# Router scores through Exp and a reciprocal, a sixth expert down in three f32r passes, and no mask of the chosen experts

**Trace summary.** How to read it: one execution, slowest core, us unless ns; L and a number is a source line. 1 busy time by engine, 2 the same in 40 slices (tenths; PEclk the granted TensorE clock), 3 DMA queues, 4 the chain that set the end, 5 groups by cost and what they waited for, 6 DMA issues and landing times.

```text
span 221.0 us, 3044 instructions
## 1 busy us (share of the span) xinstructions
PE 213.1 (96%) x900; PEld 145.3 (66%) x900; DVE 183.2 (83%) x383; ACT 176.0 (80%) x299; POOL 54.3 (25%) x48
## 2 busy tenths in 40 slices
PE   8899999999989899999999999999999999999993
PEld 8676465485756667676766767677767855675762
DVE  3796979998899968988889878989789796993684
ACT  2896998948879688996899788996799747954872
POOL 0002063322450225321260225321260225100100
PEclk9999999999999999999999999999999999999999
DMA  6990064005500256002910256003810157004801
GB/s 193 320 331 9 13 254 156 0 1 191 202 0 0 72 155 246 0 0 89 320 64 0 54 170 248 3 0 89 317 63 3 54 119 299 0 3 124 317 25 70
DMA packets 10128, 25.27 MB, mean 114 GB/s; under 512 B 1408, under 2 KB 3456, under 8 KB 9984
## 3 DMA queue, kind: packets, MB, share of 16 engines
q1 hardware_dynamic: 9680, 24.81, 32.9%
q10 hardware_dynamic: 432, 0.27, 0.4%
HBM read 22.45 MB, written 2.62 MB: 113 GB/s over the span
## 4 chain that ended last, share of the span: by engine, by line
PE 37%; ACT 23%; DVE 15%; issue 9%; DMA 9%; POOL 3%; SPq 2%; DVEq 0%; POOLq 0%; ACTq 0%
ACT L276 7%; ACT gated_hi L369 6%; DMA gates<-gate_dram 5%; PE bank L1028 5%; PE bank L1074 5%; DMA gate_dram<-gate_T 4%; PE bank L925 4%; ACT bank L356 3%; PE bank L919 3%; PE bank L921 3%; PE bank L920 3%; PE bank L973 3%; POOL x_decay L486 3%; DVE scaled_cum L597 2%; DVE h_gated L689 2%
## 5 line engine op out<-in xcount | busy, mean ns | idle before, releaser
L919 PE MATMUL bank<-x_hi,w_hi 128*128 128x512 f32 x105 | 54.8, 522 | 0.0
L276 ACT ACT_TABLE_LOAD x39 | 50.0, 1283 | 1.4 <-PEq L1207 0.7
L689 DVE TENSOR_TENSOR h_gated<-bank,gates 128x512 f32<-128x512 f32 x56 | 37.3, 682 | 6.8 <-DMA gates<-gate_dram 4.2
L920 PE MATMUL bank<-x_hi,w_lo 128*128 128x512 f32 x105 | 41.1, 392 | 0.0
L921 PE MATMUL bank<-x_lo,w_hi 128*128 128x512 f32 x105 | 41.1, 391 | 0.0
L356 ACT ACTIVATE bank<-bank 128x512 f32<-128x512 f32 x56 | 32.4, 581 | 9.5 <-PE bank L921 8.7
L1028 PE MATMUL bank<-h_shared,w_down 128*128 128x512 f32 x64 | 30.0, 593 | 0.2 <-DVE h_shared L679 0.2
L1074 PE MATMUL bank<-h_gated,w_down 128*128 128x512 f32 x58 | 29.5, 595 | 0.4 <-DVE h_gated L689 0.4
L919 PEld LDWEIGHTS bank<-x_hi,w_hi 128*128 128x128 f32 x105 | 19.7, 188 | 12.8 <-issue 9.3
L920 PEld LDWEIGHTS bank<-x_hi,w_lo 128*128 128x128 f32 x105 | 19.8, 188 | 10.4 <-issue 7.7
L679 DVE SCALAR_TENSOR_TENSOR h_shared<-silu,bank 128x512 f32<-128x512 f32 x32 | 21.8, 680 | 4.2 <-ACT silu L345 3.9
(11 more groups left out here) (151 smaller groups left out, 385.1 us busy)
## 6 DMA issues: line engine op xcount, KB each, us to landing
gates<-gate_dram SPq DMA_DIRECT2D x32, 512.0 KB, 5.7
out_T<-out_sb SPq DMA_DIRECT2D x7, 256.0 KB, 2.0
x_all<-in_xT SPq DMA_DIRECT2D x1, 1280.0 KB, 9.8
u_in<-in_uD SPq DMA_DIRECT2D x8, 128.0 KB, 3.1
x_all<-in_xT SPq DMA_DIRECT2D x3, 256.0 KB, 4.1
w_raw<-in_r1T SPq DMA_DIRECT2D x1, 512.0 KB, 6.3
w_down<-in_r2T SPq DMA_DIRECT2D x1, 512.0 KB, 7.9
gate_dram<-gate_T SPq DMA_DIRECT2D x8, 64.0 KB
```

The source lines that it names most:

```text
L276: nc.scalar.preload_act_table_set(name)
L689: tt(h_gated[k % NH][:], UP[e][:], gates[g % 2][:, e * N:(e + 1) * N], ALU.mult).then_inc(h_gated_ready, 1)
L919: nc.tensor.matmul(out, w_hi[:, w, :], hi, start=True, stop=False)
L920: nc.tensor.matmul(out, w_lo[:, w, :], hi, start=False, stop=False)
```

**Timings so far.**

- time, median of 3 (us): 222.27 (221.84 to 222.94)
- profiled execution: its time, its span (us): 222.84, 221.0
- granted TensorE clock: 0.999
- TensorE busy: 213.1 us, 96%
- VectorE busy: 183.2 us, 83%
- ScalarE busy: 176.0 us, 80%
- GpSimd busy: 54.3 us, 25%
- table loads of ScalarE (L276): 39, 50.0 us, mean 1283 ns
- gated_hi (L369) on ScalarE: 35, mean 613 ns
- gated_lo (L705) on VectorE: 28, mean 682 ns

**Reference program.**

```python
s = sigmoid(router_in @ W_router.T)
sel_scores = s + router_bias
_, topk_idx = top_k(sel_scores, 2)
s_sel = take_along_axis(s, topk_idx, axis=1)
denom = sum(s_sel, axis=1, keepdims=True)
gates = where(denom > 1e-9, s_sel / (denom + 1e-9), 1 / 2)
for e in range(8):
    h = gelu(x_flat @ r_w1[e].T)
    routed_out = routed_out + h @ r_w2[e].T * gates_full[:, e:e + 1]
out = (shared_out + routed_out) / 4
```

**Patch.** The scores of groups 2 to 8 (g = 1 to 7) come from ScalarE as exp(-z), and VectorE adds 1 and takes the reciprocal. Exp sits in the same function table as Ln, so `inverses` needs no load of its own after it. Expert 1 joins `MIDDLE`: its down is three f32r passes, and GpSimd makes its low part, while VectorE makes that of the five others. The ups of experts 6 and 7, and what follows them, stand one down earlier on TensorE. `chosen` is gone; its two readers compare `above` with 2.0 themselves. Some buffers are shared.

```diff
-MIDDLE = (2, 3, 4, 5, 6)
+MIDDLE = (1, 2, 3, 4, 5, 6)
-GATE_STEPS = 13
-KEPT_STEP = 6
+FIRST_STEPS = 12
+GATE_STEPS = 14
+KEPT_STEP = 7
...
+        minus_cond = sb("minus_cond", [128, GROUPS])
...
-        hidden = sb("hidden", [128, N])
+        hidden = x_decay
...
+        def steps_behind(g):
+            return FIRST_STEPS + GATE_STEPS * (g - 1) if g else 0
...
-                nc.scalar.activation(score_rows[:], ROUTE[:, 0:S], ACT.Sigmoid, bias=route_cond[:, g:g + 1])\
-                    .then_inc(score_rows_ready, 1)
+                if g == 0:
+                    nc.scalar.activation(score_rows[:], ROUTE[:, 0:S], ACT.Sigmoid, bias=route_cond[:, 0:1])\
+                        .then_inc(score_rows_ready, 1)
+                else:
+                    nc.scalar.activation(score_rows[:], ROUTE[:, 0:S], ACT.Exp, scale=-1.0, bias=minus_cond[:, g:g + 1])\
+                        .then_inc(score_rows_ready, 1)
...
                 if g >= 1 and nxt:
-                    load_table("natural_log_exp_and_others")
                     inverses(g + 1)
...
                 if nxt:
-                    load_table("sigmoid_and_others")
+                    load_table("natural_log_exp_and_others")
                     scores(g + 1)
...
+            def sigmas(g):
+                link = gate_link(g, 0)
                 dve.wait_ge(score_ready, g + 1)
+                link(nc.vector.tensor_scalar(t8["risen"][:], sc, 1.0, None, ALU.add))
+                link(nc.vector.reciprocal(t8["sigma"][:], t8["risen"][:]))
+
+            def compare(g):
+                if g:
+                    sigmas(g)
...
             def count(g):
...
-                link(nc.vector.tensor_scalar(t8["chosen"][:], t8["above"][:], 2.0, None, ALU.is_lt))
-                link(tt(t8["kept"][:], t8["chosen"][:], sc, ALU.mult))
+                link(nc.vector.scalar_tensor_tensor(t8["kept"][:], t8["above"][:], 2.0, score_of(g), ALU.is_lt, ALU.mult))
...
-                link(tt(t8["even"][:], t8["chosen"][:], wide(t1["empty2"]), ALU.mult))
+                link(nc.vector.scalar_tensor_tensor(t8["even"][:], t8["above"][:], 2.0, wide(t1["empty2"]), ALU.is_lt, ALU.mult))
...
                 gated_low(g, 4)
+                gated_low(g, 5)
...
-                    if e == 2 and g >= 1:
+                    if e == 1 and g >= 1:
+                        up(g, 6)
                         up(g, 7)
...
                     expert_down(g, e)
-                    if e + 5 < (E if g == 0 else E - 1):
+                    if e + 5 < (E if g == 0 else E - 2):
                         up(g, e + 5)
```

More of the change, by code:

```diff
@@ L112, in build @@
         score = sb("score", [128, S])
-        t8 = {n: sb(n, [128, GB, E]) for n in ("biased", "above", "chosen", "kept", "even", "gate_a")}
+        t8 = {n: sb(n, [128, GB, E]) for n in ("risen", "sigma", "biased", "above", "kept", "even", "gate_a")}
         t1 = {n: sb(n, [128, GB]) for n in ("denom", "empty2", "divisor", "inv_denom")}
-        pairs = {n: sb(n, [128, GB, E, E]) for n in ("lead", "beaten")}
+        lead = sb("lead", [128, GB, E, E])
+        beaten = lead
         gate_cols = sb("gate_cols", [128, S])
@@ L328, in scores @@
                 if g == 0:
-                    act.wait_ge(route_cond_ready, 1)
+                    act.wait_ge(route_cond_ready, 2)
                 else:
                     act.wait_ge(score_ready, g)
-                nc.scalar.activation(score_rows[:], ROUTE[:, 0:S], ACT.Sigmoid, bias=route_cond[:, g:g + 1])\
-                    .then_inc(score_rows_ready, 1)
+                if g == 0:
[4 more added lines that the diff above has]
+                        .then_inc(score_rows_ready, 1)
             def split_x1(g):
@@ L470, in new_infos @@
                 else:
-                    pool.wait_ge(gate_step, GATE_STEPS * (g - 1) + KEPT_STEP)
+                    pool.wait_ge(gate_step, steps_behind(g - 1) + KEPT_STEP)
                 nc.gpsimd.tensor_tensor(new_info[:], inp_cand[:], inv_sum[:], ALU.mult).then_inc(new_info_ready, 1)
@@ L633, in link, with score_of @@
                     if wait:
-                        dve.wait_ge(gate_step, GATE_STEPS * g + done)
+                        dve.wait_ge(gate_step, steps_behind(g) + done)
                 return link
-            def compare(g):
+            def score_of(g):
+                return t8["sigma"][:] if g else sc
+            def sigmas(g):
                 link = gate_link(g, 0)
                 dve.wait_ge(score_ready, g + 1)
+                link(nc.vector.tensor_scalar(t8["risen"][:], sc, 1.0, None, ALU.add))
[3 more added lines that the diff above has]
+                    sigmas(g)
+                link = gate_link(g, 2 if g else 0)
                 if g == 0:
+                    dve.wait_ge(score_ready, 1)
                     dve.wait_ge(consts_loaded, 16)
-                link(tt(t8["biased"][:], sc, per_expert(route_bias), ALU.add))
+                link(tt(t8["biased"][:], score_of(g), per_expert(route_bias), ALU.add))
                 others = t8["biased"][:].unsqueeze(2).to_broadcast([128, GB, E, E])
                 own = t8["biased"][:].unsqueeze(3).to_broadcast([128, GB, E, E])
-                link(tt(pairs["lead"][:], others, own, ALU.subtract))
-                link(tt(pairs["beaten"][:], pairs["lead"][:], margin.unsqueeze(1).to_broadcast([128, GB, E, E]), ALU.is_ge))
+                link(tt(lead[:], others, own, ALU.subtract))
+                link(tt(beaten[:], lead[:], margin.unsqueeze(1).to_broadcast([128, GB, E, E]), ALU.is_ge))
             def count(g):
-                link = gate_link(g, 3)
-                link(nc.vector.tensor_reduce(t8["above"][:], pairs["beaten"][:], AX.X, ALU.add))
-                link(nc.vector.tensor_scalar(t8["chosen"][:], t8["above"][:], 2.0, None, ALU.is_lt))
-                link(tt(t8["kept"][:], t8["chosen"][:], sc, ALU.mult))
+                link = gate_link(g, 5 if g else 3)
+                link(nc.vector.tensor_reduce(t8["above"][:], beaten[:], AX.X, ALU.add))
+                link(nc.vector.scalar_tensor_tensor(t8["kept"][:], t8["above"][:], 2.0, score_of(g), ALU.is_lt, ALU.mult))
             def divisors(g):
-                link = gate_link(g, 6)
+                link = gate_link(g, 7 if g else 5)
                 link(nc.vector.tensor_reduce(t1["denom"][:], t8["kept"][:], AX.X, ALU.add))
@@ L659, in divisors @@
                      wait=False)
-                link(tt(t8["even"][:], t8["chosen"][:], wide(t1["empty2"]), ALU.mult))
+                link(nc.vector.scalar_tensor_tensor(t8["even"][:], t8["above"][:], 2.0, wide(t1["empty2"]), ALU.is_lt, ALU.mult))
             def chosen_gates(g):
-                link = gate_link(g, 10)
+                link = gate_link(g, 11 if g else 9)
                 if g == 0:
@@ L670, in gates_out @@
             def gates_out(g):
-                dve.wait_ge(gate_step, GATE_STEPS * (g + 1))
+                dve.wait_ge(gate_step, steps_behind(g + 1))
                 if g >= 1:
@@ L765, in _ @@
             nc.vector.tensor_copy(route_cond[:], ROUTE[:, KEPT + B:KEPT + B + GROUPS]).then_inc(route_cond_ready, 1)
+            nc.vector.tensor_scalar(minus_cond[:], ROUTE[:, KEPT + B:KEPT + B + GROUPS], -1.0, None, ALU.mult)\
+                .then_inc(route_cond_ready, 1)
             effective(0)
@@ L1139, in _ @@
             gates_pre(1)
-            pe.wait_ge(route_cond_ready, 1)
+            pe.wait_ge(route_cond_ready, 2)
             keep_clock(2)
```

**Estimate beforehand.** The prediction took a no-slack loop between TensorE and VectorE as the bound: six turns at 0.9 us make 5.4 us, less about 1.4 us for slack, so 222.3 + 4.0 = 226.3 us, range 222.0 to 228.3.

**After the run.** Change in run time: +4.3%.

The kernel after takes 232.24 us (median of 4 runs, 230.2 to 233.13) against 222.40 us before on the same chips: a ratio of 1.0427, 95% interval 1.0387 to 1.0466. It is slower by 9.8 us where 4.0 us was forecast, and outside the range.

What follows compares the result with a forecast made beforehand.

Steps and rivals of the forecast that it cites:

- That TensorE's busy share does not protect it: Steady groups: TensorE has almost no idle time, yet VectorE's work from inp_cand to the next residual sets the period as much.
- the strongest way to the other side: VectorE's 1.5 us idle a group before inp_cand takes up the 0.9 us, leaving TensorE's saving: 221.2 us; faster 0.14.
- That fewer table loads give nothing: ScalarE, six groups: one 1.28 us table load fewer against one more 0.61 us split, both off the path.
- The work per turn, 0.9 us: Net work added ahead of the residual, in front of LINEAR, each group: 0.1 + 0.60 + 0.44 - 0.22 = 0.9 us.
- the 0.44: VectorE ahead of the residual: addition and reciprocal, each priced like a 0.18 us row, some 0.22 us with its gap.
- The 0.60: VectorE ahead of the residual: one more gated_lo a group, priced at 0.60 us from start to start.
- the 0.22: VectorE ahead of the residual: the dropped chosen, a row like the 0.18 us one, saves 0.22 us a group.
- The 0.1: ScalarE: one more split ahead of x1's may delay it by 0.1 us a group.
- The 1.4 us taken off for slack in some groups: About 1.4 us subtracted from the total for slack the first, sixth and seventh group may have; no row shows them.

**Why the prediction was right in its direction and wrong in its size.**

**The cause.** The change made the kernel 9.8 us slower (232.24 against 222.40 us) because it put work on VectorE into a loop without slack: VectorE's operations from inp_cand (its first on a group's gate products) to the residual x2, then TensorE's from LINEAR (the linear layer's product) to the next gate products, for which the next inp_cand waits. The change put three operations into VectorE's part of that loop: the addition and the reciprocal behind the transposed scores, 0.61 us together, and one more gated_lo, 0.60 us. The dropped mask gives 0.22 us back. A steady turn, from one LINEAR to the next, went from 25.00 to 26.22 us, and 1.19 us of that lie between inp_cand and the residual. Both additions were taken away again: with the scores by Sigmoid the turn was 25.61 us and the time 226.73 us; with expert 1's down in plain f32 and the old order of ups and downs 25.42 us and 225.42 us. (The two gains in time can't be added: in both kernels the clock of TensorE also fell less often.) And the loop was shown on the kernel before: one added subtraction of 128x512 on VectorE, useful for nothing, lengthened the turn to 25.60 us and the time by 2.7 us. The one run of the kernel after in which TensorE kept its clock took 230.2 us, so some 7.8 us are there without a fall of the clock, and about 2 us come with it.

**That TensorE's busy share does not protect it: right.** The prediction held that VectorE, busy for 83% of the span, sets the turn as much as TensorE with 96%. With the added subtraction VectorE's idle time before inp_cand grew from 6.0 to 7.5 us over four groups, instead of taking the 0.6 us up. So the strongest way to the other side that was named (that this idle time absorbs the work, 221.2 us) does not exist: LINEAR's lateness goes on to the gate products one for one, as inp_cand follows 7.84 us behind LINEAR with and without the added operation.

**That fewer table loads give nothing: right.** The kernel after has six loads less (50.0 to 42.3 us). Putting them back together with the Sigmoid made the kernel faster by 5.5 us, and took 0.61 us off the turn, as much as the addition and the reciprocal were: nothing is left for the loads.

**The work per turn, 0.9 us: too small, measured 1.22 us.** The prediction added up 0.1 us for ScalarE's extra split, 0.60, 0.44 and -0.22 us. The term that was mis-sized is the 0.44: the reciprocal of 128x32 was priced like a neighbour of 0.18 us and took 0.35 us, so that the pair cost 0.61 us. The 0.60 and the 0.22 held. The 0.1 held too, as far as it went: the product that waits for the gelu stood 6.69 instead of 6.56 us behind inp_cand. Missing was a wait that the moved order brings, priced at nothing: the product for expert 7 writes the h_gated buffer of expert 1, whose down now comes some 4 us later, and so it starts 11.82 us behind inp_cand and not 11.62. The two delays don't add up, as both end at that start. The buffer alone makes as much: on the kernel before the moved order without any other change brought the product to 11.85 us and the turn to 25.22 us, and a seventh buffer brought them back to 11.63 and 25.06 us. As a sum from the kernel after: 0.19 up to the product for expert 7, 0.60 + 0.61 - 0.22 behind it, and 0.04 us from LINEAR to the next inp_cand (7.88 against 7.84 us), 1.22 us.

**The 1.4 us taken off for slack in some groups: a guess, and mostly wrong.** Only the turns to the sixth and seventh LINEAR had some (0.65 and 0.05 us more instead of 1.22). The second grew by 2.87 us, and the last group, which the sum left out, by 0.96 us: it stays at 20.07 us without expert 1's split, and with it TensorE waits 0.38 and 0.24 us for low parts near its end. Over the six turns the two profiled executions differ by 7.2 us, where 4.0 us were forecast. About 1.5 us of that is the clock's: the second turn took 29.76 us, against 28.27 us in the kernel with expert 2's low part on GpSimd, whose steady turn is the same (26.21 us) and whose clock did not fall.

**The clock: not foreseen, about 2 us.** With expert 1's down moved back, TensorE reaches the low-rank product of group 2 earlier and stands idle for 1.63 instead of 0.73 us. In three of four runs of the kernel after the mean granted clock was 0.982 to 0.989 and the time 232.2 to 233.1 us; in the fourth it was 0.999 and 230.2 us. In the profiled one the granted clock was 0.50 from 65 to 68 us, right behind that wait, and the passes started 0.43 us apart: that is the level of 1.2 GHz, where they start 0.23 us apart at 2.4 GHz. The moved order alone on the kernel before did the same in three of ten runs. Over all kernels of this study with a wait of about 1.6 us there, 13 of 36 runs had a mean clock of 0.992 or less, and of those with about 0.7 us 4 of 41. So the longer wait makes the fall more frequent here, but is not needed for it and doesn't always bring it: the kernel after with Sigmoid waited 1.63 us too and kept its clock in all four runs. What decides stays open.

**Work taken off VectorE again: not all of it counts.** Moving expert 2's low part to GpSimd took a subtraction of 0.60 us off VectorE in every turn and left the turn at 26.21 us. It lay ahead of the product for expert 7, which stood 11.82 us behind inp_cand as before: about 0.42 us went into a wait for ScalarE's gelu, 0.07 us into VectorE's other subtractions beside GpSimd's, and 0.1 us into the wait for expert 1's buffer. This is read from its trace; a run of it with a seventh buffer was not made. Moving expert 6's low part instead, which lies behind that product, gave 0.17 us only: VectorE's remaining subtraction ran beside GpSimd's and took 1.11 instead of 0.68 us.

**What to carry to other kernels.**

Follow a loop between two engines around once before counting busy shares: if each waits for the other once a turn and one hand-over has no slack, every operation between the two hand-overs adds its full start-to-start time, unless another wait stands behind it, and idle time elsewhere on that engine does not take it up. When the order of consumers moves, look up which buffers they free and who waits for those; work taken away ahead of such a wait can give nothing. Of two delays that end at the same wait only the longer one counts. Price a small operation by a row of the same operation and shape, as a reciprocal of 128x32 (0.35 us) was twice its neighbours (0.18 us).

**What the runs showed of the hardware.**

VectorE and GpSimd slow each other when both subtract from SBUF. This showed when GpSimd also made the low part of expert 6. Its 128x512 subtraction took 1.28 us when VectorE read PSUM at that time, and 1.60 us when it started at 119.00 us, while a subtraction of VectorE's ran until 119.44 us. VectorE's next subtraction took 0.68 us alone and 1.11 us here: it started at 120.04 us, beside GpSimd's, and ended 0.55 us after GpSimd's had ended (120.60 and 121.15 us). VectorE's product of a PSUM bank with the gates in between, at 119.43 us, kept its 0.69 us. The Trainium skill says in "SBUF — State Buffer", section "Who interferes with whom", that a VectorE instruction with two SBUF inputs contends with a GpSimd instruction that reads SBUF, for a port pair that one of them holds exclusively; these four durations agree.

The granted clock of TensorE fell in some runs, and in others of the same kernel not, in kernels that have a single wait of about 1.6 us in a stretch in which TensorE is otherwise busy. In the three profiled executions that show the fall (waits of 1.63, 1.58 and 1.58 us) it came within 2 us of the end of that wait.
